# Retention attention with routed experts: a ring of PSUM banks for most products, a compact state, and decay folded into ScalarE's copies

## The edit

PSUM is divided anew. Four banks (S) hold only the scores (columns 0 to 255) and, beside them, the attention outputs; one bank belongs to the heads of one row group. The other four (R) are a ring: each further product takes the bank that was taken longest ago, in TensorE's order, and waits until its last reader is done; after the last attention output the four S banks join the ring. The state is compact, 128 x 65 for each group of four heads: it is built by products on tiles of 32 columns of the array and read by products on tiles of 32 rows, a head each. The scaling of q and k by powers of gamma leaves VectorE: the key's factor is put on v by ScalarE's copy, one activation per head, and a factor per chunk on the transposed keys by ScalarE's copy of them; the query's factor is dropped, since a row's factor cancels in the normalization (`rowsum`, its lower bound, is scaled to match). ScalarE also copies q and k with their halves swapped, for GpSimd, which multiplies by the sine in one instruction where it had two. The decay of the new state falls away. v and the transposed q and k have two buffers; the building of the state is a part of its own (STATE). `SLOTS` and `PLACES` are new.

```diff
 SLOTS = [s.split() for s in (
-    "NORM- V QK s G r YT- ROT X1- WO- QKT r x r 3 X1T- SCORES r g LOGITS- n c 1 x r x 2 OUT r s",
-    "NORM- V QK r G YT- ROT r WO- X1- g QKT x s r r SCORES 3 r n x c 1 x X1T- 2 s OUT LOGITS- r",
+    "QK NORM- s YT- V ROT WO- s x X1- QKT r g G SCORES 1 r x X1T- c r x OUT 2 LOGITS- r 3 STATE n r r",
+    "QK NORM- V YT- s G r ROT WO- QKT r s X1- SCORES X1T- n r r x c 1 OUT x g r 2 x STATE 3 r LOGITS-",
 )]
 TAIL = "r x x r s g r c n r x x r g r 1 2 3".split()
 
 PLACES = {
-    "tensor": {"RW": 2.5, "YT": -3, "QK": -1, "RT": -1},
-    "scalar": {"RH": 1, "XS": -10, "RW": 4.5, "G": 4.5},
-    "vector": {"X1": 2, "FIN": 2, "RU": -0.5},
-    "gpsimd": {"XS": -5.5, "SCAT": -1.5, "COMB": 4.5},
-    "sync": {"LD": -6},
+    "tensor": {"YT": 0.5, "RW": 1.5, "QK": -1.5, "SH": -1, "LOGITS": 2.5, "ROUTE1": 1.5, "RH": -1, "RT": -1},
+    "scalar": {"ROUTE3": 4.5, "RW": 2.5},
+    "vector": {"FIN": 2, "LOGITS": 2.5, "COMB": -1.5, "SH": 1.5, "NORM": -1, "X1T": -0.5, "YT": -1.5},
+    "gpsimd": {"SCAT": -0.5, "GATH": -2.5, "WO": 1},
+    "sync": {"LD": -5.5},
...
+BANKED = ("QK", "V", "G", "QKT", "STATE", "YT", "WO", "X1T", "LOGITS", "ROUTE1", "SH", "SW", "RT", "RH", "RU", "RW")
+
+
+def banks():
+
+
+    free, bank, before = [(i, None) for i in range(4)], {}, {}
+    for part, t in schedule_of("tensor"):
+        if part in BANKED:
+            bank[part, t], before[part, t] = free.pop(0)
+            free.append((bank[part, t], (part, t)))
+        if (part, t) == ("OUT", NT - 1):
+            free = [(4 + i, (part, t)) for i in range(4)] + free
+    return bank, before
...
-        A = ctx.enter_context(nc.psum_tensor("A", [P, 4, 512], f32))
-        B = ctx.enter_context(nc.psum_tensor("B", [P, 4, 512], f32))
+        S = ctx.enter_context(nc.psum_tensor("S", [P, 4, 512], f32))
+        R = ctx.enter_context(nc.psum_tensor("R", [P, 4, 512], f32))
+        bank_of, bank_before = banks()
+
+        def bank(part, t):
+            i = bank_of[part, t]
+            return (R if i < 4 else S)[:, i % 4, :]
+
+        OUT = slice(2 * P, 2 * P + HG * HE)
...
+            def take(part, t):
+
+                if bank_before[part, t]:
+                    before, u = bank_before[part, t]
+                    read, count = {
+                        "QK": (qk_cos, u + 1), "V": (v_sb, HEADS * (u + 1)), "G": (gate_sb, u + 1),
+                        "QKT": (qkT_sb, 3 * (u + 1)), "STATE": (state_sb, HG * updates(u)), "OUT": (gated_sb, u + 1),
+                        "YT": (yT_low, u + 1), "WO": (ln_step, 3 * u + 1), "X1T": (x1T_low, u + 1),
+                        "LOGITS": (logits_sb, u + 1), "ROUTE1": (count_read, u + 1),
+                        "SH": (hid_sb, u + 1), "SW": (base_sb, u + 1),
+                        "RT": (rx_low, u + 1), "RH": (rhid_sb, u + 1), "RU": (rhT_low, u + 1), "RW": (ry_sb, u + 1),
+                    }[before]
+                    pe.wait_ge(read, count)
+                return bank(part, t)
...
                 elif part == "SCORES":
-                    pe.wait_ge(qkT_sb, t + 1)
-                    pe.wait_ge(v_sb, t + 1)
-                    pe.wait_ge(gate_sb, t + 1)
+                    pe.wait_ge(qkT_sb, 3 * (t + 1))
+                    if t:
+                        pe.wait_ge(gated_sb, t)
                     for h in range(HEADS):
                         r, m = h % 4, h // 4
-                        last = pe.matmul(A[:, r, m * P:(m + 1) * P], qkT[r * KD:(r + 1) * KD, HG + m, :],
-                                         qkT[r * KD:(r + 1) * KD, m, :], start=True, stop=True,
+                        last = pe.matmul(S[:, r, m * P:(m + 1) * P], qkT[r * KD:(r + 1) * KD, t % 2, HG + m, :],
+                                         qkT[r * KD:(r + 1) * KD, t % 2, m, :], start=True, stop=True,
                                          tile_position=(r * KD, 0))
                     last.then_inc(scores_ps, 1)
                 elif part == "OUT":
+                    pe.wait_ge(v_sb, HEADS * (t + 1))
                     pe.wait_ge(scores_sb, 2 * t + 1)
-                    if c:
-                        pe.wait_ge(state_sb, HG * updates(t - 1))
-                        for m in range(HG):
-                            pe.matmul(A[:, 2 + m, 0:OW], qkT[:, m, :], state[:, m, :], start=True, stop=False,
-                                      skip_group_check=True)
                     for r in (2, 3, 0, 1):
                         if r == 0:
                             pe.wait_ge(scores_sb, 2 * t + 2)
                         for m in range(HG):
-                            last = pe.matmul(A[:, 2 + m, r * HE:(r + 1) * HE], scores[:, r, m, :],
-                                             v[:, 4 * m + r, :], start=(c == 0 and r == 2), stop=(r == 1),
-                                             skip_group_check=True)
+                            last = pe.matmul(S[:, r, OUT][:, m * HE:(m + 1) * HE], scores[:, r, m, :], v[:, t % 2, 4 * m + r, :],
+                                             start=(m == 0), stop=(c == 0), skip_group_check=True)
+                    if c:
+                        pe.wait_ge(state_sb, HG * updates(t - 1))
+                        for m in range(HG):
+                            for r in range(4):
+                                rows = slice(r * KD, (r + 1) * KD)
+                                last = pe.matmul(S[:, r, OUT][:, m * HE:(m + 1) * HE], qkT[rows, t % 2, m, :], state[rows, m, :],
+                                                 start=False, stop=True, tile_position=(r * KD, 0), skip_group_check=True)
                     last.then_inc(out_ps, 1)
-                    if c < CHUNKS - 1:
-                        for m in range(HG):
-                            last = pe.matmul(A[:, m, 0:OW], qk[:, t % 2, (HG + m) * P:(HG + m + 1) * P],
-                                             v[:, 4 * m:4 * m + 4, :].rearrange("p h e -> p (h e)"),
-                                             start=True, stop=True)
-                        last.then_inc(state_ps, 1)
+                elif part == "STATE":
+                    pe.wait_ge(qk_rot, t + 1)
+                    pe.wait_ge(v_sb, HEADS * (t + 1))
+                    for m in range(HG):
+                        for r in range(4):
+                            h = 4 * m + r
+                            last = pe.matmul(o[r * KD:(r + 1) * KD, m * HE:(m + 1) * HE],
+                                             qk[:, t % 2, (HEADS + h) * KD:(HEADS + h + 1) * KD], v[:, t % 2, h, :],
+                                             start=True, stop=True, tile_position=(0, r * KD))
+                    last.then_inc(state_ps, 1)
...
+                elif part == "QK":
+                    act.wait_ge(qk_proj, t + 1)
+                    if t:
+                        act.wait_ge(qk_sin, t)
+                    src = bank("QK", t).rearrange("p (h a k) -> p h a k", a=2, k=KD // 2)
+                    dst = qk_raw[:, :].rearrange("p (h a k) -> p h a k", a=2, k=KD // 2)
+                    for a in range(2):
+                        act.activation(dst[:, :, a, :], src[:, :, 1 - a, :], ACT.Copy).then_inc(qk_copied, 1)
                 elif part == "V":
                     act.wait_ge(v_proj, t + 1)
-                    act.activation(v[:, :, 0:HD], A[:, 1, :].rearrange("p (h e) -> p h e", h=HEADS), ACT.Copy).then_inc(v_sb, 1)
+                    if t == 0:
+                        act.wait_ge(s_cst, 16)
+                    if t >= 2:
+                        act.wait_ge(out_ps, t - 1)
+                        act.wait_ge(state_ps, updates(t - 2))
+                    for h in range(HEADS):
+                        act.activation(v[:, t % 2, h, 0:HD], bank("V", t)[:, h * HD:(h + 1) * HD], ACT.Copy,
+                                       scale=key_scale[:, h:h + 1]).then_inc(v_sb, 1)
                 elif part == "G":
                     act.wait_ge(g_proj, t + 1)
                     if t:
-                        act.wait_ge(gated_sb, HG * t)
-                    act.activation(gate[:, :], A[:, 2, :], ACT.Silu).then_inc(gate_sb, 1)
+                        act.wait_ge(gated_sb, t)
+                    act.activation(gate[:, :], bank("G", t), ACT.Silu).then_inc(gate_sb, 1)
                 elif part == "QKT":
                     act.wait_ge(qkT_ps, t + 1)
-                    act.activation(qkT[:, :, :], A[:, 3, :].rearrange("p (k n) -> p k n", k=4), ACT.Copy).then_inc(qkT_sb, 1)
+                    if t >= 2:
+                        act.wait_ge(out_ps, t - 1)
+                    src = bank("QKT", t).rearrange("p (k n) -> p k n", k=4)
+                    act.activation(qkT[:, t % 2, 0:HG, :], src[:, 0:HG, :], ACT.Copy).then_inc(qkT_sb, 1)
+                    for m in range(HG):
+                        act.activation(qkT[:, t % 2, HG + m, :], src[:, HG + m, :], ACT.Copy,
+                                       scale=per_chunk_inv[:, m:m + 1]).then_inc(qkT_sb, 1)
...
```

(143 more changed lines are left out.)

120 lines of the change are left out of this document (45 added, 75 removed).

## What the kernel has to compute

```python
q, k, v, g = x @ wq, x @ wk * KEY_DIM ** (-0.5), x @ wv, x @ wg
qr = q * cos + rotate_every_two(q) * sin
kr = k * cos + rotate_every_two(k) * sin
qk = einsum('bhik,bhjk->bhij', qr, kr) * mask      # mask: causal, gamma_h ** (i - j), each row scaled
qk = qk / clip(abs(qk.sum(-1)), 1.0, None)
out = einsum('bhij,bhjd->bihd', qk, vr)
out = out * rsqrt(mean(out * out, -1) + EPS)
x = layernorm(x + (silu(g) * out) @ wo)
...
logits = x @ router_w + router_b                   # best 2 of 8, softmax over them
expert = (silu(x @ w1) * (x @ w3)) @ w2
x = layernorm(x + sum of gates * routed experts + shared experts)
```

## The kernel as it stood

| | before |
|---|---|
| time, median of 3 | 1485.3 us (1484.4 to 1489.67) |
| profiled execution: its time, its span | 1486.25 us, 1484.5 us |
| TensorE matmuls busy | 1265.7 us (85%), 8704 records |
| TensorE weight loads busy | 1109.9 us (75%) |
| VectorE busy | 1004.4 us (68%), 2590 |
| GpSimd busy | 636.9 us (43%), 683 |
| ScalarE busy | 483.2 us (33%), 1048 |
| granted TensorE clock, mean | 0.919 |
| 0 to 100 us: TensorE busy, clock | 72.0 us, 0.81 |
| 100 to 1380 us: TensorE busy, clock | 1150.2 us, 0.94 |
| 1380 to 1485 us: TensorE busy, clock | 43.5 us, 0.72 |

### Its profile

One profiled execution on the slowest core, in us unless ns is written; L12 is line 12 of the kernel. 1 busy time (PEld: TensorE's weight loads), 2 busy tenths in 40 slices (PEclk: granted clock), 3 DMA queues, 4 the chain that ended last, 5 costly groups with the idle time before them and its releaser, 6 DMA issues.

```text
span 1484.5 us, 26423 instructions
## 1 busy us (share of the span) xinstructions
PE 1265.7 (85%) x8704; PEld 1109.9 (75%) x8704; DVE 1004.4 (68%) x2590; ACT 483.2 (33%) x1048; POOL 636.9 (43%) x683
## 2 busy tenths in 40 slices
PE   5888888999989898998999998989899998975660
PEld 3667777888888887887878877888788877864550
DVE  3565565567767776777777777777777777763534
ACT  3232222343434333343333333433334333321230
POOL 1233345233634366344644365345634464426404
PEclk8788888999999999999999899999999999987885
DMA  4151001111222232222222232222322222214432
GB/s 158 43 199 36 15 22 64 51 57 51 90 75 79 65 102 86 64 79 93 97 83 72 71 111 83 79 79 66 106 72 79 79 97 82 65 55 136 151 99 92
DMA packets 87182, 121.88 MB, mean 82 GB/s; under 512 B 9264, under 2 KB 72752, under 8 KB 86960
## 3 DMA queue, kind: packets, MB, share of 16 engines
q1 hardware_dynamic: 74768, 86.63, 18.2%
q0 software_dynamic: 12288, 33.57, 7.0%
HBM read 70.89 MB, written 55.57 MB: 85 GB/s over the span
## 4 chain that ended last, share of the span: by engine, by line
PE 38%; issue 29%; POOL 22%; DVE 8%; ACT 2%; DMA 1%; POOLq 0%; SPq 0%; DVEq 0%; ACTq 0%
PE B L458 16%; PE A L458 8%; POOL xg L731 5%; POOL qk_w L769 5%; PE A L521 4%; POOL rms L774 4%; POOL back L743 3%; PE A L527 2%; POOL hid_l L785 2%; PE A L515 2%; POOL x_l L758 2%; POOL rstd L779 2%; PE B L599 1%; DVE rx_l L1034 1%; DVE qk_s L953 1%
## 5 line engine op out<-in xcount | busy, mean ns | idle before, releaser
L774 POOL TENSOR_TENSOR rms<-meansq,minus_half 128x8 f32<-128x8 f32 x64 | 106.9, 1671 | 290.6 <-DVE meansq L918 290.4
L769 POOL TENSOR_TENSOR qk_w<-qk_s,cst 128x256 f32<-128x256 f32 x128 | 124.4, 992 | 134.3 <-DVE qk_s L953 134.3
L743 POOL DMA_INDIRECT back<-yg,slots x128 | 127.5, 996 | 82.5 <-issue 73.4
L458 PE MATMUL A<-watt_h,x_h 128*128 128x512 f32 x384 | 135.1, 434 | 24.6 <-DVE state_new L911 13.0
L521 PEld LDWEIGHTS A<-v,scores 128*128 128x128 f32 x1024 | 144.6, 219 | 5.2 <-DVE scores L965 1.3
L731 POOL DMA_INDIRECT xg<-x,slots x128 | 126.8, 991 | 41.9 <-issue 35.3
L521 PE MATMUL A<-v,scores 128*128 128x65 f32 x1024 | 142.5, 300 | 1.0 <-DVE scores L965 1.0
L458 PE MATMUL B<-wf_h,rx_h 128*128 x368 | 117.0, 318 | 23.3 <-DVE rhT_l L1044 13.1
L458 PE MATMUL A<-watt_l,x_h 128*128 128x512 f32 x384 | 126.3, 412 | 0.0
L458 PE MATMUL A<-watt_h,x_l 128*128 128x512 f32 x384 | 125.4, 409 | 0.0
L779 POOL TENSOR_TENSOR rstd<-var_eps,minus_half 128x1 f32<-128x1 f32 x64 | 35.4, 553 | 187.8 <-DVE var_eps L992 187.8
(11 more groups left out here) (136 smaller groups left out, 3404.1 us busy)
## 6 DMA issues: line engine op xcount, KB each, us to landing
xr<-xg SPq DMA_DIRECT2D x88, 256.0 KB, 3.1
yg<-ry SPq DMA_DIRECT2D x88, 256.0 KB, 2.2
xraw<-xT SPq DMA_DIRECT2D x32, 256.0 KB, 4.0
xres<-x SPq DMA_DIRECT2D x32, 256.0 KB
out<-base SPq DMA_DIRECT2D x32, 256.0 KB, 2.2
base<-w_ffn SPq DMA_DIRECT2D x10, 384.0 KB, 3.4
xg<-x,slots POOLq DMA_INDIRECT x128
back<-yg,slots POOLq DMA_INDIRECT x128, 2.8
```

Source lines behind the costliest of these rows:

```text
L458: last = pe.matmul(o, lhsT, rhs, start=(k == 0), stop=(k == len(pairs) - 1))
L743: pool.indirect_dma_start(back[:, t % GATHERS, i, :], None, yg[b.r % 2][0:b.tiles * P, :], bass.IndirectOffsetOnAxis(ap=slots[:, b.r % LIS ...
L769: pool.tensor_tensor(dst[:, :, lo:hi], src[:, :, half - lo:KD - lo], s, ALU.mult).then_inc(qk_sin, 1)
L774: pool.tensor_tensor(rms[:, :], meansq[:, :], minus_half[:, :], ALU.pow).then_inc(rms_sb, 1)
```

## Measured

| | before | after |
|---|---|---|
| time, median | 1486.7 us (1484.4 to 1489.7) | 1433.1 us (1432.4 to 1436.8) |
| profiled execution: time, span | 1486.25, 1484.5 us | 1432.37, 1430.7 us |
| TensorE matmuls busy | 1265.7 us | 1209.5 us |
| TensorE idle (span less busy) | 218.8 us | 221.2 us |
| VectorE, ScalarE, GpSimd busy | 1004.4, 483.2, 636.9 us | 911.4, 608.1, 606.3 us |

A forecast was written before the change was run, and what follows sets the result against it. The prediction took TensorE as the bound, busy for 1150 of 1280 us between 100 and 1380 us. Its sum was 1485 - 20 (products) - 20 (waits) + 5 (ring) = 1440 us, range 1392 to 1492 us.

The forecast's parts named there:

- The term for shorter products on the state: TensorE's products that build and read the state, made small tiles, save about 40 us in all, half of it central: 20 us.
- VectorE's relief: VectorE loses near 1.9 us a tile, about 120 us of its 1004; TensorE's waits counted 20 us shorter.
- The ring of banks: Products on TensorE wait where a ScalarE or VectorE copy comes late in the ring of four: 5 us given back.
- the count of waits: TensorE's wait for the state update (13.0 us) goes, that for yT's low half (20.3 us) may shrink: 20 us counted.

## Afterwards

### Why the prediction was right

The forecast was 1440 us, from 1392 to 1492; the kernel took 1433.1 us, 53.6 us less than before. The direction, the size and the engine that bounds the kernel were right. Its sum was not the sum that was measured.

- **The term for shorter products on the state, 20 us: right.** It was put at half of 40 us because the start of each group is exposed. With the products made full width again (such a kernel leaves out the separate state of each head, and only its time is read) the changed kernel took 1449.4 us, 16 us more. The loads are shorter by more than that (0.54 and 0.27 us for 0.74 each), but the build starts about 0.2 us late.
- **VectorE's relief, 20 us less waiting: the relief was real, the way was not.** The forecast took near 120 us of work off VectorE; its busy time fell by 93.0 us (1004.4 to 911.4). With two instructions of 74.3 us in all put ahead of the rotation of q and k and of the state's update, the changed kernel took 1459.1 us, 26 us more. The waits named, for the state (13.0 us) and for the low half of yT (20.3 us), did go, but waits for y (43.2 us), for the rotated q and k (18.9 us) and for the scores (16.6 us) came, and TensorE's idle time in all stayed: 218.8 us before, 221.2 us after. The gain shows as busy time, at a higher clock.
- **The ring of banks, 5 us given back: the right order of size for what is left over.** The forecast was that products wait where a copy that frees their bank comes late. With the small products and the orders undone and VectorE's two instructions added, the ring, the double buffers, the heavier ScalarE and a part of VectorE's relief remain of the change; that kernel took 1493.2 us against 1485.4. They cost more than they bring by themselves, if by little. The ring's own share was not measured.
- **What the sum left out: the orders, the largest single part.** With the old orders the changed kernel took 1467.6 us, 34 us more, nearly all of it busy time at a lower clock. Before, TensorE counted the rows of each expert right behind the last logits and stood still for 2.75 us in each block of eight tiles (22.0 us in all), waiting for VectorE's scan; then it ran for several us at half clock (0.50). Moving that count behind the next attention output, with its result in a bank that no near product wants, together with VectorE's second routing step, made the old kernel 36 us faster (1485.4 to 1449.5 us; TensorE busy for 23.8 us less and idle for 16.8 us less) and left no window under 0.95 between 240 and 1240 us. Moving them with the bank left as it was did nothing (1487.9 us), since the next product then waited for the bank.

The main cause of the outcome is thus the new orders, and in them, as far as a run singles one out, that TensorE's long stops at the routing and the half clock behind them went. Taken out of the kernel before, they are worth 36 us. The change takes them out too: the wait for the scan fell from 22.0 to 0.7 us, and the clock lost between 240 and 1240 us (what the granted clock lacks to 1) from 29.5 to 10.3 us. The orders as a whole are worth 34 us in the changed kernel (1433.1 to 1467.6 us); VectorE's relief (26 us for its two instructions) and small tiles (16 us) come next. They do not add up to 53.6 us by sum, since they overlap: 76 us apart, 60 us together. That the forecast came so near is in part luck: what it left out or sized too small is taken back by the overlap (16 us) and by what the rest of the change costs (8 us). The step that was wrong is the count of waits: the list of TensorE's waits before has the scan at 22.0 us, the largest of those that name an engine's result, and the change gives that part another place and bank; the prediction took two others, and priced a wait at its own length, without the clock behind it.

What stays open: in the changed kernel the routing count was not put back by itself, so how much of the 34 us of the orders belongs to it is not known. With the old orders the wait for the scan is back with 23.0 us, but of the 77.2 us of clock lost between 240 and 1240 us only 30.7 us lie around the routing waits; where the other dips come from was not traced. Nor is it shown what decides whether a stop is followed by a lower clock: stops of 2.0 us had it in the kernel before, one of 2.4 us in the changed kernel had not.

### What to carry to other kernels

Price a stop of the bounding engine with what follows it: here 22.0 us of waiting in eight stops was worth 36 us, so look at the granted clock in the windows right behind each long wait, since not every wait lowers it. A part that is moved out of a wait needs a result buffer that is free as long; otherwise the wait moves to the buffer's next user, and the time stays. And when idle time is the same before and after, don't conclude that waits did not matter: with 218.8 us idle before and 221.2 us after, the clock lost between 240 and 1240 us was 29.5 and 10.3 us.

### What the runs showed of the hardware

- **Products on 32-column tiles overlap.** Sixteen records (eight products of 65 columns) load in 0.27 us, with about 0.2 us exposed ahead of the group; two full-width products of 260 columns take 0.74 us and start at once.
- **Small copies on ScalarE are dear.** A copy of 128 x 64 from PSUM with a scale per row takes 330 ns, one of 128 x 512 took 599 ns: eight of the former are 4.4 times one of the latter. ScalarE was busy for 43% of the changed kernel's span, and TensorE waited for it for 1.5 us in all.
- **A stop of TensorE can cost more than its length, and need not.** Behind the six stops of 2.9 to 3.0 us at the routing between 240 and 1240 us the granted clock was 0.50 each time; behind six of 2.0 us it was lower four times, behind six of 2.4 us twice. The group of loads that takes 1.97 us at full clock took 3.09 us.
- **A VectorE product of two SBUF arrays is held up by GpSimd.** The product of y and rms took 688 ns on average before and 1309 ns after, up to 2315 ns for one, since it now meets GpSimd's product for q and k:

```profile
648.17 1.30 POOL L780 TENSOR_TENSOR qk_w<-qk_raw,cst 128x512 f32<-128x512 f32 x1 [1.60 <-ACT qk_raw L642]
648.73 1.28 DVE L981 TENSOR_TENSOR y<-y,rms 128x512 f32<-128x512 f32 x1
```

GpSimd's ends at 649.47 us, y's 0.54 us later. In the changed kernel with VectorE's extra work, which shifts the two apart, y's product took 777 ns, and with the old orders 707 ns. In the kernel before it was another product that was slowed: the last step of the rotation took 1047 ns on average, and 684 ns after.

```profile
L961 DVE TENSOR_TENSOR qk<-qk,qk_w 128x512 f32<-128x512 f32 x64 | 67.0, 1047 | 17.4 <-POOL qk_w L769 17.4
```

The Trainium skill has GpSimd and a VectorE instruction with two SBUF inputs take turns on a shared pair of ports ("SBUF — State Buffer", SBUF: two separate sides); the trace agrees. Y is now what TensorE waits for longest in all (43.2 us).
